# Adapter and gated FFN on one core: maxima of h, first loads, filler matmuls and residual additions are moved

**Profile.** One profiled execution on the slowest core, in us unless ns is written; L12 is line 12 of the kernel. 1 busy time (PEld: TensorE's weight loads), 2 busy tenths in 40 slices (PEclk: granted clock), 3 DMA queues, 4 the chain that ended last, 5 costly groups with the idle time before them and its releaser, 6 DMA issues.

```text
span 1640.4 us, 19248 instructions
## 1 busy us (share of the span) xinstructions
PE 1589.3 (97%) x7038; PEld 718.6 (44%) x7038; DVE 1364.4 (83%) x1503; ACT 973.2 (59%) x767; POOL 208.2 (13%) x162
## 2 busy tenths in 40 slices
PE   8878989999999999999999999999998999999999
PEld 3334444444444444444444444444443444444444
DVE  4888888898889987699888888888769989999972
ACT  2555666333333322598878778777587686767630
POOL 0022100000011000041221211100000221322121
PEclk8978999999999999999999999999999999999999
DMA  9698503552556665688877777777797666756611
GB/s 352 232 296 262 200 1 130 205 180 119 190 170 196 207 231 200 242 316 271 273 262 257 264 260 262 258 254 252 275 351 288 236 244 244 282 218 256 243 65 52
DMA packets 111437, 372.96 MB, mean 227 GB/s; under 512 B 12850, under 2 KB 19826, under 8 KB 91906
## 3 DMA queue, kind: packets, MB, share of 16 engines
q1 hardware_dynamic: 102642, 355.23, 62.7%
q10 hardware_dynamic: 8720, 16.78, 2.7%
HBM read 225.60 MB, written 146.37 MB: 227 GB/s over the span
## 4 chain that ended last, share of the span: by engine, by line
PE 80%; DVE 8%; DMA 5%; issue 3%; ACT 3%; POOL 1%; SPq 1%; DVEq 0%; ACTq 0%; POOLq 0%
PE psum L1723 10%; PE psum L1725 10%; PE psum L1724 10%; PE psum L1768 9%; PE psum L1769 9%; PE psum L1770 9%; PE psum L1839 6%; PE psum L1840 6%; PE psum L1841 6%; PE psum L1675 3%; PE psum L1660 2%; DVE wgs L1512 2%; DMA hmem<-s_scr 2%; DMA hmem<-up_scr 2%; POOL hmem L710 1%
## 5 line engine op out<-in xcount | busy, mean ns | idle before, releaser
L1723 PE MATMUL psum<-hmem 128*128 128x512 f16 x768 | 291.1, 379 | 0.0
L1725 PE MATMUL psum<-hmem 128*128 128x512 f16 x768 | 291.1, 379 | 0.0
L1724 PE MATMUL psum<-hmem 128*128 128x512 f16 x768 | 291.1, 379 | 0.0
L1768 PE MATMUL psum<-hmem,wgs 128*128 128x512 f16 x672 | 255.4, 380 | 3.5 <-ACT hmem L799 2.5
L1769 PE MATMUL psum<-hmem,wgs 128*128 128x512 f16 x672 | 255.4, 380 | 0.0
L1770 PE MATMUL psum<-hmem,wgs 128*128 128x512 f16 x672 | 255.3, 380 | 0.0
L1839 PE MATMUL psum<-hmem 128*128 128x512 f16 x532 | 203.1, 382 | 8.4 <-ACT hmem L988 4.4
L1840 PE MATMUL psum<-hmem 128*128 128x512 f16 x532 | 202.9, 381 | 0.0
L1841 PE MATMUL psum<-hmem 128*128 128x512 f16 x532 | 202.7, 381 | 0.0
L1223 DVE CUSTOM_DVE_ANT_0 hmem<-psum,hmem 128x512 f32<-128x512 f32 x192 | 127.6, 687 | 41.6 <-PE psum L1770 38.4
L1415 DVE TENSOR_REDUCE umax<-hmem 128x2048 f32 (+1 forms) x47 | 107.4, 2286 | 44.6 <-ACT wgs L898 39.8
(11 more groups left out here) (217 smaller groups left out, 2602.7 us busy)
## 6 DMA issues: line engine op xcount, KB each, us to landing
gate_scr<-hmem SPq DMA_DIRECT2D x48, 1024.0 KB, 5.0
hmem<-gate_scr SPq DMA_DIRECT2D x48, 1024.0 KB, 7.3
hmem<-up_scr SPq DMA_DIRECT2D x48, 1024.0 KB, 6.9
up_scr<-hmem SPq DMA_DIRECT2D x47, 1024.0 KB, 4.7
hmem<-xT_in SPq DMA_DIRECT2D x16, 1024.0 KB, 6.7
hmem<-x_in SPq DMA_DIRECT2D x16, 1024.0 KB, 8.0
wgs<-g_scr SPq DMA_DIRECT2D x32, 512.0 KB, 7.5
hmem<-xT_in SPq DMA_DIRECT2D x32, 512.0 KB, 4.8
```

The costliest lines, as they stand in the source:

```text
L1723: T.matmul(half[m % 2][:, o, :], hi, ah, start=(kt == 0), stop=False)
L1724: T.matmul(half[m % 2][:, o, :], hi, al, start=False, stop=False)
L1725: last = T.matmul(half[m % 2][:, o, :], lo, ah, start=False, stop=(kt == HK - 1))
L1768: T.matmul(bank[:, g, :], hi, mh, start=first, stop=False, skip_group_check=chained)
```

**Starting point.**

- median of 3 runs: 1639.46 us (1636.64 to 1639.56)
- profiled execution: its time, its span: 1642.21 us, 1640.4 us
- TensorE busy: 1589.3 us (97%)
- VectorE busy: 1364.4 us (83%)
- ScalarE busy: 973.2 us (59%)
- GpSimd busy: 208.2 us (13%)
- mean granted TensorE clock: 0.982

**Reference program.**

```python
z = jax.nn.relu(jnp.einsum('bsh,bhk->bsk', hidden, Wd) + bd)        # 512 -> 128
y = hidden + jnp.einsum('bsk,bkh->bsh', z, Wu) + bu                 # 128 -> 512
h = (y - mu) * jax.lax.rsqrt(var + EPS) * g + b

def act_qdq(x):                        # one scale for the whole tensor
    qmax = 2.0 ** 15 - 1.0
    scale = jnp.maximum(jnp.max(jnp.abs(x)) / qmax, 1e-12)
    return jnp.clip(jnp.round(x / scale), -qmax - 1.0, qmax) * scale

x = act_qdq(h)
up = act_qdq(x @ lpbq_dequant(w_up).T)                              # 512 -> 1536
gate = act_qdq(x @ lpbq_dequant(w_gate).T)
sig = fixed_qdq_u16(jax.nn.sigmoid(gate))
gate = act_qdq(gate * sig)
o = act_qdq(gate * up)
out = x_in + o @ lpbq_dequant(w_down).T                             # 1536 -> 512
```

**Patch.** The maxima of h get a table of their own. In a batch with `gate_lower`, that is done in the place where the maximum was (before `shifts`), and the maxima of these batches come later, the last ones two and three to a batch. The block maxima of the weights move ahead by up to one batch. The first loads are issued batch by batch; the bias table is written and read for the first two batches from ScalarE's queue. TensorE does y(0) before z(1), and 14 filler matmuls stand before the last batch's transposes. In down, the addition of the carried sums to the residual moves from GpSimd to VectorE, right before the operation that adds the last product.

```diff
+        reduce_at = {3: (0,), 4: (1,), 9: (2,), 10: (3,), 11: (4,), 12: (5, 6), 13: (7, 8, 9), 14: (10, 11, 12)}
...
             load_xT(0)
             sp.wait_ge(ids_in, 16)
-            load_wd(0)
-            load_col(0)
-            load_xT(1)
-            load_wd(1)
-            load_col(1)
-            sp.wait_ge(bias_ok, 1)
-            sp.dma_start(b_scr, bias_part).then_inc(bias_out, 16)
-            load_x_in(0)
-            load_xT(2)
-            load_wd(2)
-            load_y(0)
-            load_y(1)
-            load_x_in(1)
-            load_col(2)
+            for b in range(3):
+                if b > 0:
+                    load_xT(b)
+                p = profile(b)
+                load_wd(b, p)
+                load_col(b, p)
+                if b < 2:
+                    load_wup(b, p)
+                    load_x_in(b)
+            load_blocks(0, 0, [0])
             load_x_in(2)
-            load_blocks(0, 0, [0, 1])
+            load_blocks(0, 0, [1])
...
-            def pad(i, kind):
-                q = 4 * i + kinds.index(kind)
-                pool.wait_ge(x_moved[q % XR], 32 * (q // XR) + 16)
-                pool.wait_ge(d_copy, 6 * (i - 1) + {"c11": 2, "c21": 4, "c22": 6, "c12": 6}[kind])
-                nc.gpsimd.tensor_tensor(xr[q % XR], xr[q % XR], carry[kind == "c21"], ALU.add).then_inc(d_add, 1)
...
+            act.wait_ge(ids_in, 16)
+            first_two = [act.value_load(ids_sb[0:1, b:b + 1], min_val=0, max_val=n_prof - 1) for b in range(2)]
+            act.wait_ge(bias_ok, 1)
+            act.dma_start(b_scr, bias_part).then_inc(bias_out, 16)
+            act.wait_ge(bias_out, 16)
+            for b in range(2):
+                act.dma_start(bup[b], b_scr[bass.ds(first_two[b], 1)].rearrange("a r n -> (a r) n")).then_inc(in_y[b], 16)
             relu(0)
...
             for b in range(B - 1):
                 stats(b)
-                if b >= 2:
-                    reduce_h(b - 2)
+                if b in (1, 2):
+                    block_maxima(0, 0, b)
+                if b in split_at:
+                    gate_lower(split_at[b])
+                elif b in reduce_at:
+                    reduce_h(reduce_at[b][0])
                 shifts(b)
-                if b == 1:
+                if b == 0:
                     block_maxima(0, 0, 0)
                 if b == 2:
-                    block_maxima(0, 0, 1)
-                    block_maxima(0, 0, 2)
                     scales_first(0, 0, 1, 3)
                 if b == 3:
                     scales_second(0, 0, 1)
-                if b in split_at:
-                    gate_lower(split_at[b])
                 if b in quant_at:
                     unit_quant(quant_at[b])
+                for j in reduce_at.get(b, ())[b not in split_at:]:
+                    reduce_h(j)
...
-                dve.wait_ge(d_add, 4 * (i - 1) + pads.index(kind) + 1)
+                done = 4 * (i - 1) + results.index(kind) + 1
+                dve.wait_ge(x_moved[q % XR], 32 * (q // XR) + 16)
+                dve.wait_ge(d_copy, 6 * (i - 1) + {"c11": 2, "c21": 4, "c22": 6, "c12": 6}[kind])
+                V.tensor_tensor(xr[q % XR], xr[q % XR], carry[kind == "c21"], ALU.add).then_inc(d_add, 1)
+                dve.wait_ge(d_add, done)
...
             z_mm(0)
-            z_mm(1)
             pe.wait_ge(const_ok, 3)
             y_mm(0)
+            z_mm(1)
...
             transposes(B - 2)
+            pe.wait_ge(w_lo, 1)
+            for _ in range(14):
+                keep_busy(pz, wgs[:, 0, 0:P], wgs[:, 0, 0:S])
             pe.wait_ge(yn_half_ok, 1)
             transposes(B - 1)
```

More of the change, by code:

```diff
@@ L318, in adaln_ffn @@
         pads = ("c11", "c21", "c22", "c12")
+        results = ("c11", "c22", "c12", "c21")
         def out_count(i, kind):
@@ L397, in profile, with load_wd, load_col, load_wup @@
                 return sp.value_load(ids_sb[0:1, b:b + 1], min_val=0, max_val=n_prof - 1)
-            def load_wd(b):
-                p = profile(b)
+            def load_wd(b, p):
                 sp.dma_start(wdn[wd_place(b)], wd_dn[bass.ds(p, 1)].rearrange("a p (k n) -> p (a k) n", n=KB)).then_inc(in_z[wd_place(b)], 16)
-            def load_col(b):
-                p = profile(b)
+            def load_col(b, p):
                 sp.dma_start(col[b % 4], cols[bass.ds(p, 1)].rearrange("a p n -> p (a n)")).then_inc(in_c[b % 4], 16)
+            def load_wup(b, p):
+                sp.dma_start(wup[b % 2], wu_dn[bass.ds(p, 1)].rearrange("a p n -> p (a n)")).then_inc(in_y[b % 2], 16)
             def load_y(b):
                 p = profile(b)
-                sp.dma_start(wup[b % 2], wu_dn[bass.ds(p, 1)].rearrange("a p n -> p (a n)")).then_inc(in_y[b % 2], 16)
-                if b == 0:
+                load_wup(b, p)
+                if b == 2:
                     sp.wait_ge(bias_out, 16)
@@ L473, in _ @@
                     load_xT(b + 3)
-                    load_wd(b + 3)
+                    p = profile(b + 3)
+                    load_wd(b + 3, p)
                 if b + 2 < B:
@@ L481, in _ @@
                     wait(sp, h_evac, 4 * b)
-                    load_col(b + 3)
+                    load_col(b + 3, p)
                 if b == 0:
@@ L980, in carry_out @@
                 if n == 0:
+                    wait(act, d_add, 4 * (i - 1) - 1)
+                if n == 1:
                     wait(act, d_add, 4 * (i - 1))
-                if n == 1:
-                    wait(act, d_add, 4 * (i - 1) - 2)
                 if n == 2:
@@ L1657, in z_mm @@
                 if b != 1:
-                    wait(pe, z_act, b)
+                    wait(pe, z_act, 1 if b == 2 else b)
                 for kt in range(HK):
@@ L1732, in ffn @@
                     pair_of_batches(i)
-            pe.wait_ge(w_lo, 1)
             for _ in range(24):
```

**Effect.** The kernel needs nearly the same time, 0.48% more.

The changed kernel takes 1645.47 us (median of 8, 1642.4 to 1648.65), the kernel before beside it 1637.62 us (median of 8, 1633.88 to 1639.56): ratio 1.0048, 95% interval 1.0038 to 1.0057. It is slower by 7.85 us; 1629.5 us had been forecast.

A forecast was written before the change was run, and what follows sets the result against it. It took TensorE as nearly full in down (99.5 of 100 us) and held back by waits in the adapter. Terms 4 + 4 + 4 - 4 + 1 = 9 us less, plus 1 for the clock: 1629.5 us, range 1621 to 1637.

The forecast's parts named there:

- The postponed maxima cost about 4 us: Adapter, batches 13 and 14: three maxima each where VectorE has room for one more, so about 4 us come back.
- The maximum on the loop of weight units is worth 4 us: Adapter, batches 5 to 9: a 2.20 us maximum leaves the buffer loop three times; 4 us less, 6 at most.
- Batch 2 gives 4 us: Adapter, batch 2: first maximum (2.20 us) leaves the chain and one block maximum moves into idle time; together 4 us less.
- The start gives 4 us: Adapter start: bias table on ScalarE's queue and y(0) ahead of z(1) let TensorE start sooner; 4 us less.
- The filler gives 1 us: Adapter end: filler matmuls occupy an idle TensorE; at most 1 us less.
- the clock 1 us: Extra term added to the sum: a clock that falls less gives 1 us.
- Down counts 0: Down product: 28 additions of 1.2 us just fill VectorE, but GpSimd waits end and f16 differences shorten; counted 0.
- The way to slower that had been named: VectorE bounds down at about 1 us per product pair, late maxima outweigh the loop's gain: about 1644 us; slower 0.07.

**Why the prediction was wrong.**

The measured time is 7.85 us over the kernel before, where 1629.5 us had been forecast, 10 us less than the 1639.46 us known for the kernel before. The main cause is the maxima of h that were put off to the last batches: with them alone back in their old places the changed kernel took 1634.81 us instead of 1645.47, and the distance from the statistics of batch 13 to those of batch 15 fell from 27.25 to 18.30 us (18.17 before the change). That edit also shortened the second cause by 4.33 us in its profile, so not all of the 10.7 us are the late maxima's. The second cause is that batch 3 waits for GpSimd's power, which stands behind a change of GpSimd's configuration: with that batch's power taken off GpSimd and replaced by a rough straight line on VectorE, the changed kernel took 1636.41 us. With both edits it took 1630.65 us. Against both causes stands a gain in down that was not forecast: with its additions alone moved, the kernel before took 1633.46 us instead of 1637.63.

The profiles of the two kernels, read at the last statistics of the batches, share out the adapter's 10.25 us: -0.97 up to batch 2, +2.95 from there to the first weight unit's quantization, -0.81 to batch 13 and +9.08 to batch 15. The forecast had -4, -4, -4 and +4 for them, so the largest cost is the last, and the term farthest off is that of batch 2 (7 us). With -4.2 in down that makes +6.1; the other 1.8 us are within the 6 us by which executions of the changed kernel differ.

- **"The postponed maxima cost about 4 us": the step behind the largest cost, mis-sized; they cost 9.1 us.** It took 2.14 us of free VectorE time as given in every late batch, from a window between 190 and 200 us, and priced two batches at 2.2 us over that. That free time was VectorE waiting for TensorE's next y product. For batch 14 this came near: two more maxima of 2.2 us each made its distance from batch 13 longer by 3.00 us (13.08 us against 10.08). For batch 15 there is no such time: before, it followed batch 14 by 8.09 us, in which VectorE stood still for 0.34 us. Its distance grew by 6.08 us (14.17 against 8.09), more than the two maxima's own 4.4 us: TensorE, idle for 4.59 us behind VectorE, then took 3.78 us for four matmuls of y(15) that had taken 1.98 us before (granted clock 0.50 between 216.8 and 221 us, which is 1.2 GHz; 1.00 before).
- **"The maximum on the loop of weight units is worth 4 us": wrong, it is worth nothing.** The load of weight unit 4 was asked for 1.87 us earlier, but it landed no earlier (VectorE started on it at 143.32 us, 142.59 before, and waited 3.33 us for it, 1.55 before). The loads look like the limit of that loop: the DMA engines' share is 1.05 from 100 to 125 us and 0.95 from 123 to 145 us. From one unit in the same buffer to the next it takes 28.99 and 30.89 us without the maxima, 28.76 and 30.35 us with them back (30.04 and 31.09 in the kernel before). The chain of the kernel before had said so: its longest piece in each round was the unit's DMA, 11.7 and 12.7 us, and the 2.2 us of the maximum only stood ahead of it.
- **"Batch 2 gives 4 us": the step farthest off. It was right as far as VectorE goes, and then lost to a wait that the sum did not have; the stretch got 2.95 us longer.** Batch 3 followed batch 2 by 10.18 us, 15.94 before. But what VectorE had been doing in that time had hidden the time that GpSimd needs on either side of its maximum over partitions (taken behind batch 2, for the scales of the weights), where its configuration changes. Sooner at its wait, VectorE stood 9.15 us for the power of batch 3. With the power off GpSimd, unit 0 came 27.10 us after batch 2, against 35.96 with it and 33.01 before: the gain of 5.9 us was there, and the 8.9 us that the power on GpSimd costs turned it into a loss of 3.
- **"The start gives 4 us": at most 1 us of it lasts.** Batch 0 came 3.9 us earlier in the profiled executions, batches 1 and 2 only 1.0 us. Before, z(1) ran ahead of y(0), which even then came only after an idle time of 3.16 us. Now y(0) runs ahead of z(1); it waited 4.17 us for its bias table and started 2.2 us earlier (15.59 against 17.79 us), but z(1) and z(2) then stood ahead of y(1) where only z(2) had. Over all profiled executions batch 2 came at 45.0 to 50.4 us with the new order and at 46.2 and 48.5 us with the old.
- **"The filler gives 1 us, the clock 1 us": neither shows.** From the last statistic of batch 15 to the first matmul of the gate product it takes 13.0 us in both kernels, and the mean granted clock is 0.983 against 0.982.
- **"Down counts 0": the mechanism was right, the size was off.** The operations did get shorter as forecast (f16 differences from 1486 to 1219 ns, products from 2762 to 2344 ns), which paid for the added 1217 ns each: VectorE was busy 92.5 us of 100, 91.7 before. What had not been counted are TensorE's own gaps: 99.47, 99.50 and 99.33 us busy in the three stretches of 100 us from 1300 to 1600 us, 100.00 in each now, which is 1.7 us; between 1240 and 1300 us it is 53.09 of 60 us with the additions moved alone, 51.40 before, another 1.7 us. From the first to the last matmul of down's seven products it is 396.6 us before and 393.5 us with the additions moved alone; the 1.1 us that are left of the 4.2 lie within the interval of that measurement (2.3 to 6.7 us). The Trainium skill (SBUF — State Buffer, Who interferes with whom) says that a VectorE instruction with two inputs in SBUF contends with a GpSimd instruction that reads SBUF. The f16 differences, which have two such inputs, agree with it: 1220 ns with the additions off GpSimd, 1486 before.
- **The way to slower that had been named** (VectorE becomes the bound in down, and the late maxima cost more than the loop gives, 1644 us) had two halves. VectorE as the bound in down did not come; the late maxima did, and sufficed together with a wait that had not been seen, since in the profile before it was hidden behind VectorE. That 1644 us is near the measured 1645.47 us is luck.

**What to carry to other kernels.**

Work that is taken out of one stage must be paid where it goes: count the free time of the very batches that receive it, and take the last one, where nothing is left to hide behind, at its full price and with the clock that TensorE's wait costs (1.8 us on four matmuls here). Before pricing an operation on a loop, look at what ends the loop's longest wait; where it is a load while the DMA engines are busy (share 0.95 to 1.05 here), an earlier request may land no earlier, as here. Where an engine's stage gets shorter, look through the idle rows of the others for waits that its old length had covered.

**What the hardware showed that had not been expected.**

- GpSimd needs some 7 to 11 us when it goes over to its maximum over partitions and again when it goes back: 8.40 and 10.57 us in the changed kernel, 7.54 and 7.11 with the maxima back in their old places, 9.55 on the way to it with batch 3's power on VectorE. In the kernel before, where VectorE ended both gaps, they were at most 7.86 and 6.86 us. The profile has no busy instruction in that time, only the change of configuration ahead of it. The longer ones stand where the DMA engines move more (9.55 us at a share of 0.81, 7.11 at 0.50), but 10.57 us stand at 0.61; that the loads lengthen it was not tested.
- Which code GpSimd holds seems to last, as far as one profile of each kernel shows it, from one execution to the next. Its first select came at 1.56 us where the program ends with plain additions on GpSimd, and at 9.8 to 10.9 us in all five kernels whose last work on it is the maximum over partitions (the changed one, three made from it, and the kernel before with the additions moved).
- Two kernels with the same first loads can stand 4.7 us apart by batch 0 (23.18 and 27.91 us), so a gain at the start is read from more than one profile.
